# Normalisations inside the mixtures, weights fetched earlier, and the delta mixer's state product taken once for keys and queries

## What was changed

The normalisations n1, n2 and n3 and the store stage are no stages of their own. `Norm` does them inside the mixtures, a group at a time: GpSimd adds the update to `resid`, VectorE takes the moments, GpSimd the power, ScalarE applies them. moe0 normalises its own input (front) and the delta mixer's (back), moe1 its own input, and moe1 adds and stores its rows. The loops of the mixtures are unrolled, and units go on across groups. moe0's experts are loaded in the encoder into space of four layers' weights that are no longer needed, the delta mixer's weights at the start of the kernel, those of the gate and of moe1 in the long filter. In the delta mixer one product, with the state as the stationary operand, gives keys and queries together; it comes out turned, so the residual is computed turned and then turned back by a transpose on VectorE. Beta weights are widened on chip, and the first iteration of VectorE stands ahead of its masks.

```diff
+    def experts(self):
+        flat = self.mats[:, 0:4, :].rearrange("p l n -> p (l n)")
+        n_up = NE * 4 * P
+        return (flat[:, 0:n_up].rearrange("p (e i f h) -> p e i f h", e=NE, i=2, f=2),
+                flat[:, n_up:].rearrange("p (e f d) -> p e f d", e=NE, f=2))
+
+    def fetch_experts(self, sp, a):
+        up, down = self.experts()
+        sp.dma_start(up, a["moe0_up"]).then_inc(self.experts_in, 16)
+        sp.dma_start(down, a["moe0_down"]).then_inc(self.experts_in, 16)
...
+        @block.sync
+        def _(sp):
+            sp.wait_ge(x_ready, 4 * ngroups)
+            w.fetch_experts(sp, a)
+            sp.wait_ge(w.experts_in, 32)
...
+class Norm:
+
+    def __init__(self, s, tag, resid, normed):
+        self.resid, self.normed = resid, normed
+        self.st6 = s.sb(tag + "_st6", [P, TILES, 6])
+        self.mv = s.sb(tag + "_mv", [P, 2, TILES, 2])
+        self.veps = s.sb(tag + "_veps", [P, 2, TILES])
+        self.rstd = s.sb(tag + "_rstd", [P, 2, TILES])
+        self.shift = s.sb(tag + "_shift", [P, 2, TILES])
+        self.summed, self.stats, self.var_ready, self.rstd_ready, self.shift_ready, self.applied = (
+            s.sem(tag + "_" + n) for n in ("summed", "stats", "var_ready", "rstd_ready", "shift_ready", "applied"))
+
+    def tiles(self, g):
+        return slice(g * TILES, (g + 1) * TILES)
+
+    def add(self, pool, g, update):
+        pool.tensor_tensor(self.resid[:, self.tiles(g), :], self.resid[:, self.tiles(g), :], update, ALU.add
+                           ).then_inc(self.summed, 1)
+
+    def moments(self, dve, g):
+        dve.wait_ge(self.summed, g + 1)
+        if g:
+            dve.wait_ge(self.stats, 2 * TILES * g)
+        for t in range(TILES):
+            dve.bn_stats(self.st6[:, t, :], self.resid[:, g * TILES + t, :]).then_inc(self.stats, 1)
+
+    def variance(self, dve, g):
+        dve.wait_ge(self.stats, 2 * TILES * g + TILES)
+        if g >= 2:
+            dve.wait_ge(self.applied, TILES * (g - 1))
+        for t in range(TILES):
+            dve.bn_aggr(self.mv[:, g % 2, t, :], self.st6[:, t, :]).then_inc(self.stats, 1)
+        dve.wait_ge(self.stats, 2 * TILES * (g + 1))
+        dve.tensor_scalar(self.veps[:, g % 2, :], self.mv[:, g % 2, :, 1], 1e-5, None, ALU.add).then_inc(self.var_ready, 1)
+
+    def power(self, pool, g, mhalf):
+        pool.wait_ge(self.var_ready, g + 1)
+        pool.tensor_tensor(self.rstd[:, g % 2, :], self.veps[:, g % 2, :], mhalf, ALU.pow).then_inc(self.rstd_ready, 1)
+
+    def shifts(self, dve, g):
+        dve.wait_ge(self.rstd_ready, g + 1)
+        dve.scalar_tensor_tensor(out=self.shift[:, g % 2, :], in0=self.mv[:, g % 2, :, 0], scalar=-1.0,
+                                 in1=self.rstd[:, g % 2, :], op0=ALU.mult, op1=ALU.mult).then_inc(self.shift_ready, 1)
+
+    def apply(self, act, g):
+        act.wait_ge(self.shift_ready, g + 1)
+        for t in range(TILES):
+            act.activation(self.normed[:, g * TILES + t, :], self.resid[:, g * TILES + t, :], ACT.Identity,
+                           scale=self.rstd[:, g % 2, t:t + 1], bias=self.shift[:, g % 2, t:t + 1]).then_inc(self.applied, 1)
...
+            def total_of(g):
+                pool.wait_ge(acc_step, TILES * experts * (g + 1))
+                if gated:
+                    back.add(pool, g, acc[:, g % 2, :, :])
+                else:
+                    if g >= 2:
+                        pool.wait_ge(row_out[g % 2], 16 * (g // 2))
+                    pool.tensor_tensor(row[:, g % 2, :, :], resid[:, g * TILES:(g + 1) * TILES, :], acc[:, g % 2, :, :],
+                                       ALU.add).then_inc(row_ready, 1)
+
+            front.add(pool, 0, x[:, 0:TILES, :])
+            pool.memset(mhalf[:, :], -0.5).then_inc(const_ready, 1)
             for e in range(NE):
                 pool.memset(index[:, e:e + 1], float(e)).then_inc(const_ready, 1)
             pool.memset(rw[:, :, :, :], 1.0).then_inc(const_ready, 1)
-
-            def fetch(g):
-                pool.tensor_copy(xg[:, :].rearrange("p (t c) -> p t c", t=TILES),
-                                 x[:, bass.ds(g * TILES, TILES), :]).then_inc(xg_ready, 1)
-
-            def store(g):
-                pool.wait_ge(acc_ready, g + 1)
-                pool.tensor_copy(x[:, bass.ds(g * TILES, TILES), :], acc[:, :, :]).then_inc(stored, 1)
-
-            pool.sem_inc(stored, 1)
-            fetch(0)
-            pool.wait_ge(xt_done, 1)
-            fetch(1)
-            with pool.Fori(0, ngroups - 2) as g:
-                pool.wait_ge(xt_done, g + 2)
-                fetch(g + 2)
-                store(g)
-            store(ngroups - 2)
-            store(ngroups - 1)
+            pool.wait_ge(const_ready, 1)
+            front.power(pool, 0, mhalf[:, :])
+            for g in range(ngroups):
+                if g + 1 < ngroups:
+                    front.add(pool, g + 1, x[:, (g + 1) * TILES:(g + 2) * TILES, :])
+                    front.power(pool, g + 1, mhalf[:, :])
+                if g:
+                    total_of(g - 1)
+                    if gated:
+                        back.power(pool, g - 1, mhalf[:, :])
+            total_of(ngroups - 1)
+            if gated:
+                back.power(pool, ngroups - 1, mhalf[:, :])
...
+            turn(0)
+            pe.wait_ge(weights_in, 32)
+            for n in range(NU + 2):
+                g, u = n // U, n % U
+                if n < NU:
+                    expand(n)
+                    if n == 0:
+                        pe.wait_ge(loaded, 16 * NLOAD)
+                        logits(0)
+                    if g + 1 < ngroups and u == TURN:
                         turn(g + 1)
-                    if u == ROUTE and not last:
-                        logits(g + 1, 1 - b)
-                    if u >= 2:
-                        contract(g, u - 2)
-
-            pe.wait_ge(loaded, 16 * NLOAD)
-            turn(0)
-            logits(0, 0)
-            group(0, 0)
-            with pe.Fori(0, ngroups // 2 - 1) as i:
-                group(2 * i + 1, 1)
-                group(2 * i + 2, 0)
-            group(ngroups - 1, 1, last=True)
+                    if g + 1 < ngroups and u == ROUTE:
+                        logits(g + 1)
+                if n >= 2:
+                    contract(n - 2)
...
+            front.apply(act_e, 0)
+            copy_x(0)
+            for n in range(NU):
+                g, u = n // U, n % U
+                hidden(n)
+                if n == 1:
+                    scores(0)
+                if g + 1 < ngroups:
+                    if u == APPLY:
+                        front.apply(act_e, g + 1)
+                    if u == TURN:
+                        copy_x(g + 1)
+                    if u == MARK:
+                        scores(g + 1)
+                if gated and g and u == 9:
+                    back.apply(act_e, g - 1)
+            if gated:
+                back.apply(act_e, ngroups - 1)
...
+            front.moments(dve, 0)
+            front.variance(dve, 0)
+            front.shifts(dve, 0)
+            dve.wait_ge(const_ready, NE + 2)
             dve.wait_ge(loaded, 16 * NLOAD)
-            choose(0)
-            mark(0)
-            weigh(0, 0)
-            group(0, 0)
-            with dve.Fori(0, ngroups // 2 - 1) as i:
-                group(2 * i + 1, 1)
-                group(2 * i + 2, 0)
-            group(ngroups - 1, 1, last=True)
-
+            for n in range(NU + 3):
+                g, u = n // U, n % U
+                if n < NU:
+                    if gated:
+                        product(n)
+                    if n == 0:
+                        choose(0)
+                    if n == 1:
+                        mark(0)
+                    if n == 2:
+                        weigh(0)
+                    if g + 1 < ngroups:
+                        if u == MOMENTS:
+                            front.moments(dve, g + 1)
+                        if u == VARIANCE:
+                            front.variance(dve, g + 1)
+                        if u == SHIFTS:
+                            front.shifts(dve, g + 1)
+                        if u == CHOOSE:
+                            choose(g + 1)
+                        if u == MARK:
+                            mark(g + 1)
+                        if u == WEIGH:
+                            weigh(g + 1)
+                    if gated and g:
+                        if u == 5:
+                            back.moments(dve, g - 1)
+                        if u == 6:
+                            back.variance(dve, g - 1)
+                        if u == 8:
+                            back.shifts(dve, g - 1)
+                if n >= 3 and unit(n - 3)[2] == blocks - 1:
+                    gather(n - 3)
+            if gated:
+                back.moments(dve, ngroups - 1)
+                back.variance(dve, ngroups - 1)
+                back.shifts(dve, ngroups - 1)
...
+            pool.wait_ge(loaded, 64)
```

(123 more changed lines are left out.)

284 lines of the change are left out of this document (123 added, 161 removed).

## The program it belongs to

```python
x = x + encoder(layernorm(x))        # 6 layers: linear attention with 16 heads, and an MLP of 512
x = x + moe0(layernorm(x))           # 8 experts, gated with silu, hidden 256; the best 2 of 8 per token
x = x + delta_mixer(layernorm(x))    # below
x = x + moe1(layernorm(x))           # 8 experts and a shared one, relu squared, hidden 128; the best 2 of 8

def delta_step(S, q_i, k_i, u_i, w_i):   # chunks of 32 tokens, 4 heads of 32
    attn = where(incl_lower, q_i @ k_i.T, 0)
    u_adj = u_i - w_i @ S                # u = T @ (v*beta), w = T @ (k*beta), T the inverse of I + M
    out_i = q_i @ S + attn @ u_adj
    S = S + k_i.T @ u_adj
    return S, out_i
# then two causal filters over the values (5 and 64 taps), a gate that mixes the four
# streams, an RMS norm and an output projection
```

## The kernel as it stood

| quantity | us |
|---|---|
| median of 3 runs | 2836.45 |
| the profiled execution's own time | 2843.94 |
| its span | 2842.2 |
| TensorE busy over the span | 2343.0 |
| VectorE busy | 1695.6 |
| last TensorE instruction of the encoder to the first of moe0, TensorE idle | 46.5 |
| TensorE idle ahead of the first transposes of the gate, released by VectorE | 16.1 |
| out_row, first addition of the store stage, starts at | 2832.0 |

### Profiler output for the unedited kernel

How to read it: one execution, slowest core, us unless ns; L and a number is a source line. 1 busy time by engine, 2 the same in 40 slices (tenths; PEclk the granted TensorE clock), 3 DMA queues, 4 the chain that set the end, 5 groups by cost and what they waited for, 6 DMA issues and landing times. The chain is left out here.

```text
span 2842.2 us, 78133 instructions
## 1 busy us (share of the span) xinstructions
PE 2343.0 (82%) x33552; PEld 1578.0 (56%) x33552; DVE 1695.6 (60%) x3920; ACT 1050.9 (37%) x1914; POOL 1095.0 (39%) x979
## 2 busy tenths in 40 slices
PE   2899999999999999999992999993666666686487
PEld 1566666666666666666661556661455555433365
DVE  2676766767667676676663454546744541386576
ACT  3343433433434334343332222223323221464454
POOL 2245454554445544455454000004743640385100
PEclk9999999999999999999995999996766655798799
DMA  3000000000000000000001000000000000100001
GB/s 136 2 1 2 2 2 2 2 2 1 2 2 2 2 1 2 2 1 2 2 1 45 1 1 0 0 1 4 3 4 4 4 4 4 67 1 0 18 0 30
DMA packets 13804, 25.63 MB, mean 9 GB/s; under 512 B 2096, under 2 KB 10800, under 8 KB 12720
## 3 DMA queue, kind: packets, MB, share of 16 engines
q1 hardware_dynamic: 13488, 20.93, 2.1%
HBM read 18.83 MB, written 2.10 MB: 7 GB/s over the span
## 5 line engine op out<-in xcount | busy, mean ns | idle before, releaser
L709 DVE TENSOR_TENSOR enc_sm<-enc_b_sc,enc_cm 128x2048 f32<-128x2048 f32 x192 | 440.0, 2292 | 273.3 <-PE enc_b_sc L389 272.9
L963 PEld LDWEIGHTS moe_b_y<-moe_down,moe_hid 128*128 128x128 f32 x1600 | 205.1, 193 | 98.0 <-issue 66.8
L404 PE MATMUL enc_b_o<-enc_sm,enc_vx 128*32 128x128 f32 x6144 | 225.2, 275 | 19.4 <-DVE enc_sm L709 19.4
L619 ACT ACTIVATE enc_hid<-enc_b_b,wts_cols 128x512 f32<-128x512 f32 x192 | 132.0, 688 | 293.1 <-PE enc_b_b L519 293.1
L963 PE MATMUL moe_b_y<-moe_down,moe_hid 128*128 128x128 f32 x1600 | 213.4, 278 | 25.8 <-DVE moe_acc L1095 24.5
L404 PEld LDWEIGHTS enc_b_o<-enc_sm,enc_vx 128*32 128x32 f32 x6144 | 159.5, 109 | 109.3 <-issue 107.6
L389 PE MATMUL enc_b_sc<-enc_qx,enc_kf 32*128 32x256 f32 x3072 | 220.0, 400 | 0.0
L530 PE MATMUL enc_b_a<-wts_mats,enc_hid 128*128 128x128 f32 x1536 | 213.1, 282 | 0.0
L954 PE MATMUL moe_b_v<-moe_xT,moe_up 128*128 128x512 f32 x400 | 206.7, 602 | 5.1 <-ACT moe_hid L1008 5.1
L530 PEld LDWEIGHTS enc_b_a<-wts_mats,enc_hid 128*128 128x128 f32 x1536 | 187.6, 192 | 41.3 <-issue 25.9
L519 PE MATMUL enc_b_b<-enc_h1T,wts_mats 128*128 128x512 f32 x384 | 206.2, 619 | 3.0 <-ACT enc_h1T L658 1.6
(11 more groups left out here) (314 smaller groups left out, 5222.5 us busy)
## 6 DMA issues: line engine op xcount, KB each, us to landing
wts_mats<-in_enc_mats SPq DMA_DIRECT2D x6, 768.0 KB, 11.0
fir_tz<-in_dlt_long SPq DMA_DIRECT2D x4, 1024.0 KB, 8.0
wts_rows<-in_enc_rows SPq DMA_DIRECT2D x6, 448.0 KB, 11.6
top_resid<-in_x SPq DMA_DIRECT2D x8, 256.0 KB, 4.9
moe_up<-in_moe_up SPq DMA_DIRECT2D x1, 2048.0 KB, 7.7
out_y<-out_row SPq DMA_DIRECT2D x8, 256.0 KB, 3.5
moe_down<-in_moe_down SPq DMA_DIRECT2D x1, 1024.0 KB, 9.7
moe_up<-in_moe_up SPq DMA_DIRECT2D x1, 576.0 KB, 4.2
```

The lines of the kernel that those rows point to most:

```text
L404: ins = pe.matmul(where[r], vx[:, b, t, 8 * f + 2 * r + par, :], sm[:, t % 2, r, 2 * f + par, :], start=(f == 0 and par == 0), stop=(par = ...
L619: act.activation(hid[:, f, :], b_b[:, :], ACT.Relu, bias=cols[:, layer(it), K_BF1 + f:K_BF1 + f + 1]).then_inc(hid_ready, 1)
L709: dve.tensor_tensor(sm[:, t % 2, :, :, :], b_sc[:, :, :].rearrange("p r (j i) -> p r j i", j=4), cm[:, :].unsqueeze(1).unsqueeze(1).to_bro ...
L963: last = pe.matmul(b_y[e % 2][:, t * D:(t + 1) * D], hid[:, u % 3, t * P:(t + 1) * P], down[:, e, f, :], start=(f == 0 and t == 0), stop=( ...
```

## On the chip

The edit saved 3.6% of the run time.

| kernel | median us | lowest to highest | runs | ratio, 95% interval |
|---|---|---|---|---|
| before | 2837.39 | 2835.1 to 2839.25 | 4 | |
| after | 2735.24 | 2734.17 to 2738.48 | 4 | 0.9642 [0.9626, 0.9659] |

The profiled execution of after took 2734.17 us (span 2732.4). That of before lies 6.5 us above its median, so the two spans differ by 110 us where the times differ by 102.

The account below looks back on a forecast made before the run. The prediction saw barrier-closed stages, TensorE busiest inside them and idle between. Savings of 69 (boundaries) + 5 (gate) + 5 (end) + 8 (mixtures) + 12 (delta mixer) = 99 us gave 2738 us, range 2708 to 2772.

Parts of the forecast that it names:

- boundaries: Ahead of both mixtures and the delta mixer: earlier loads and only one group's normalisation left save 28 + 21 + 20 = 69 us.
- The estimate for what remains: At each boundary, one group's normalisation (add, four moments, power, four applications) stays, an estimated 6 to 7 us.
- the room left beside it: TensorE waits still allowed after the change: 18 us ahead of moe0, 11 ahead of moe1, 11 ahead of the delta mixer.
- The gate's weights: Ahead of the gate: prefetched weights cut perhaps 5 us of TensorE's 16 us wait.
- Inside the mixtures: In moe0 and moe1: units flow across groups without a drain, bringing back 8 of 32 us of TensorE idle time.
- the claim that VectorE has room for the normalisations: Inside both mixtures: VectorE, busy 168 of 343 and 110 of 164 us, can take the normalisations.
- The delta mixer: Separate state-query products vanish, an estimated 18 us elapsed; the longer residual costs about 6 us unhidden; net 12 us saved.
- The cost term: In the delta mixer: the residual takes 0.45 us more each, 25 us in all, all but about 6 hidden by TensorE work.
- The end: At the kernel's end: storing rows inside the second mixture takes off 5 us.
- The strongest way to the other side: Delta mixer's residual unhidden, moments stalling TensorE in both mixtures, boundary savings eaten: about 2,850 us; chance of slower 0.02.

Follow-up runs that it names:

- the six runs: Six follow-up kernels, each the kernel after with parts of the change put back, moved later or slowed; medians from 2729.49 to 2758.8 us.

## Afterwards

### Why the sum came out right, and which of its terms did not

The kernel went from 2837.39 to 2735.24 us, where 2738 was predicted. The total was right within 3 us, but by terms that missed in both directions: three were too small, two too large and one was left out, and by the traces they add up to 110 us and not to 99. So the closeness is partly luck. The larger part, the boundaries, was foreseen in mechanism and nearly in size.

**The main cause, boundaries: predicted 69 us, measured 76 us.** The main cause of the gain is that the normalisations of seven groups in eight no longer stand between stages with TensorE idle. The three gaps shrank from 46.8, 31.5 and 33.1 us to 17.4, 8.8 and 8.9, which is 76.3 us of the 110 between the traces. With the two front normalisations put back as stages and all else kept, the kernel took 2758.8 us, 23.6 us more, and the two gaps were 18.1 and 18.2 us longer. The estimate for what remains, 6 to 7 us for one group, was met: 6.96 us. The prediction's waits less what it left are 70.5 us; 69 comes of rounding each down. What was too careful was the room left beside it at the delta mixer and moe1 (11 us each against 8.8 and 8.9).

The two halves of the cause overlap. In the pair of traces the gaps of moe0 and moe1 lost 53.6 us, with the stages put back only 36.3 returned; the other 17.3 are no longer spent on weight loads. Yet with all loads moved back to their stages these two gaps stayed at 17.4 and 8.8 us, because a load then runs under the first group's chain. So a load's wait shows only where the norm stage delays its issue and nothing is left to hide it; either edit removes it, and the second adds little: with all loads at their stages again moe0 took 2.1 us more and the delta mixer's gap 3.2 us more. Both edits undone together were not run, other than as the kernel before.

**The gate's weights: predicted 5 of 16 us, measured 0.** The prediction credited part of TensorE's wait ahead of the gate to weights fetched earlier. This step failed. The wait ahead of the gate's transposes is 16.1 us before, after, and with the loads at the start of the stage. VectorE released it before as well, and the prediction gave the load its 5 us without following that release back. The trace of after shows a computed chain: TensorE's first transposes wait for VectorE's scaled output weights, and this scaling stands behind a square of 1.91 us, three reductions of 2.3 us and then three table loads of 1.28 us on ScalarE with small operations between. The weights' arrival is no link in it.

**Inside the mixtures: predicted 8 us, measured 24 us, with a loss inside that wasn't foreseen.** The mechanism, units flowing across groups without a drain, was right, but its size was not. A drain here is TensorE contracting a group's last two units before it expands the next group. moe0 went from 368.8 to 350.3 us: 12.7 us in seven waits of TensorE for VectorE's additions at group ends went away, and 1.6 us at the first hidden values. The other 4.2 of the 18.5 us weren't traced to a wait. About half of them is the clock: before was granted 0.92 in the first 45 us of moe0 and 0.96 in two later stretches of 45 us (an estimated 7.2 us lost), after 0.89 in the first 45 us (5.0 us). Two more kernels, both with the routing of moe0 late and its chain slowed, took 2751.89 us with the drain and 2739.42 us without, and the 12.5 us between them are seven waits of 1.7 us.

In moe1 the same flow would have brought 15.2 us (165.1 us before, 149.9 with the normalisations kept outside), but the claim that VectorE has room for the normalisations didn't make them free there: TensorE waits 8.7 us in seven turns for the next group's normalised input, and 9.4 us of the 15.2 are given back. It was not VectorE that ran out of room. In six of the seven turns its last value, the shift, was ready 3.3 us before ScalarE began to apply it. The four applications take 1.63 us on ScalarE, they stand behind the hidden values of the same unit, and TensorE comes to the turn one unit later, 1.14 us before they are through. In moe0 the turn stands two units behind, and the units are longer (2.7 us against 2.2): there the input is ready 2.9 us ahead of it, and with the normalisations kept outside moe0 gained only what its clock explains. Whether a turn one unit later would have freed moe1 wasn't run.

**The start: not in the prediction, 5.1 us lost.** Four weight transfers for the delta mixer are issued within the first block, from 13.95 to 18.0 us, and the first normalisation starts at 19.13 instead of 14.00 us.

**The delta mixer: predicted 12 us net, measured about 8 in the traces.** Its start-up grew by 8.2 us, which gives back a third of the gap saved ahead of it. The first iteration of VectorE now stands ahead of the masks. Before, the masks were through ahead of it, and the power on GpSimd followed the sum of squares within 0.2 us:

```profile
1975.79 0.18 DVE L1763 TENSOR_SCALAR dlt_ss<-dlt_ss 128x32 f32<-128x32 f32 x1
...
1976.15 5.76 POOL L1279 TENSOR_TENSOR dlt_rn<-dlt_ss,dlt_mhalf 128x32 f32<-128x32 f32 x1 [11.84 <-DVE dlt_ss L1763]
```

Now the masks stand between the sum of squares (ready at 1908.57 us) and the power (1916.62 us), and TensorE's wait for the keys is 13.8 us instead of 6.3. This is the timeline of after:

```profile
1908.39 0.18 DVE L1904 TENSOR_SCALAR dlt_ss<-dlt_ss 128x32 f32<-128x32 f32 x1
...
1910.72 0.36 DVE L2039 TENSOR_REDUCE dlt_eye<-dlt_full 128x32 f32<-128x128 f32 x1
...
1916.22 0.32 DVE L2050 TENSOR_TENSOR dlt_couple<-dlt_compact 128x160 f32<-128x160 f32 x1
1916.62 5.43 POOL L1420 TENSOR_TENSOR dlt_rn<-dlt_ss,dlt_mhalf 128x32 f32<-128x32 f32 x1 [1.98 <-DVE dlt_couple L2050]
```

That the order of masks and first iteration is the reason is read from this chain; it wasn't undone alone. The steady part gained 16.0 us. With the old recurrence put back it lost 9.1 us of it (355.3 us, 2740.64 us in all). In five kernels with the new recurrence untouched this part took 342.9 to 350.4 us, so the recurrence is worth 5 to 12 us, and the rest of the 16 is open. The granted clock averaged 0.64 before, 0.65 with the old recurrence and 0.67 after, which is an estimated 261, 249 and 229 us at the lower of its two levels. Half of the 32 us between the first and the last is the whole 16 us; which of the two, products or clock, led the other isn't shown. The cost term was sized well: the query products' 28.5 us and the old key products' 25.1 us became 34.9 us of products twice as wide (286 ns against about 231), and TensorE's waits for the residual grew from 3.4 to 8.5 us, 5.1 us against the 6 predicted for the longer residual.

**The end: predicted 5 us, measured 6.4.** Rows are stored as moe1 finishes them, and only the last is left.

The strongest way to the other side was that the residual's longer chain isn't hidden and the moments between products stall TensorE in each unit of both mixtures (2850 us). The chain did reach TensorE, but by 5 us in all, and the normalisations stalled it in one mixture only, once per group and by the place of their last link.

Sum by the traces: 76.3 + 24.3 + 7.8 + 6.4 - 5.1 = 109.7 us, with 0.1 us in the stretches left out.

### What to carry to other kernels

Work at a barrier with the main engine idle is worth almost its full time once it is folded into a neighbouring stage, but check the fold link by link: the question is not whether the engines have idle time, but whether the last link ends before the main engine's next need. Here it did where the need stood two units behind that link's place in the program, and not where it stood one unit behind. When two edits remove the same wait (a load and the stage that delays its issue), count the wait once, and look at what issuing early holds up. Before crediting a prefetch, follow the instruction that releases the wait back through its own inputs; at the gate it was a computed chain that no load touches.

### What the runs showed of the hardware

- A tiny VectorE operation can take as long as its neighbour on GpSimd. The shift of 128x4 values took 1.22 us at 1530.58, beside a GpSimd addition of 128x512 that ran from 1530.52 for 1.26 us; the same operation alone, in the first norm stage, took 0.15 us. Over its 16 instances the mean is 364 ns. The Trainium skill, "SBUF — State Buffer", section "SBUF: two separate sides", says that VectorE with two inputs from SBUF and GpSimd share a port pair as an exclusive lock, held for a whole instruction; this trace agrees, both ends lie within 0.02 us. The delay stands in the chain of the gaps ahead of both mixtures.
- Issuing a transfer held SyncE's queue for 0.43 to 1.48 us each at the start of the kernel, and a block's end waits for that.
- A 32x32 product with 64 moving columns took 286 ns against 230 ns with 32, so keys and queries together cost 1.24 times one of them. Both are means, over stretches in which the granted clock averaged 0.67 and 0.64.
- A link of the routing chain took 0.33 us from start to start with one more increment, against 0.21 to 0.22 us without. The kernel before has that increment in its links, the one after doesn't.
- The same stage starts at a different clock from run to run. The first 45 us of moe0 were granted 0.86 to 0.94 in the traces of before, after and the six runs, and a difference of 0.05 there is 2.2 us, as much as some of the effects looked for.
